# State-space layer with a mixture of experts: one scan and one product for two channel tiles in blocks 0 to 6, with four PSUM banks for states

**Profiler page.** One profiled execution on the slowest core, in us unless ns is written; L12 is line 12 of the kernel. 1 busy time (PEld: TensorE's weight loads), 2 busy tenths in 40 slices (PEclk: granted clock), 3 DMA queues, 4 the chain that ended last, 5 costly groups with the idle time before them and its releaser, 6 DMA issues.

```text
span 1481.5 us, 17683 instructions
## 1 busy us (share of the span) xinstructions
PE 1252.7 (85%) x4966; PEld 917.1 (62%) x4966; DVE 1242.0 (84%) x1547; ACT 893.8 (60%) x1971; POOL 1202.3 (81%) x638
## 2 busy tenths in 40 slices
PE   3765475789988988989998997999989998979987
PEld 2542121577677757866776766775877676746556
DVE  6589885799978998899988997899889988877853
ACT  4543434586757766686767675776757574645531
POOL 0445888898899889987999889998999799987840
PEclk8577877899999999999999998999999999979989
DMA  5765453788598758986797768886889579466641
GB/s 175 260 224 163 144 212 128 244 243 266 169 312 244 230 176 261 292 254 199 210 306 239 233 184 277 248 273 182 260 282 272 176 206 306 143 201 211 202 132 57
DMA packets 153281, 325.82 MB, mean 220 GB/s; under 512 B 21576, under 2 KB 36304, under 8 KB 147808
## 3 DMA queue, kind: packets, MB, share of 16 engines
q1 hardware_dynamic: 133984, 272.91, 55.6%
q0 software_dynamic: 13056, 41.95, 12.2%
q10 hardware_dynamic: 6144, 9.83, 1.8%
HBM read 259.75 MB, written 39.71 MB: 202 GB/s over the span
## 4 chain that ended last, share of the span: by engine, by line
POOL 31%; issue 24%; PE 23%; DVE 7%; ACT 4%; DMA 3%; SPq 1%; POOLq 0%; DVEq 0%; ACTq 0%
PE prod L1056 18%; POOL hxc L778 12%; POOL dbu L767 11%; DVE state L1445 4%; POOL slot_x L754 4%; DMA late<-moe 2%; PE prod L1108 1%; PE prod L1245 1%; POOL hxc L786 1%; PE prod L1246 1%; POOL dtu L806 1%; POOL dt L799 1%; ACT late L1022 1%; ACT state L854 1%; DVE hxc L1413 1%
## 5 line engine op out<-in xcount | busy, mean ns | idle before, releaser
L1445 DVE TENSOR_TENSOR_SCAN state<-state,carry,dbu 128x512 f32<-128x512 f32 x512 | 657.3, 1284 | 115.7 <-ACT state L854 62.9
L767 POOL TENSOR_TENSOR dbu<-dtu,bb 128x1024 f32<-128x1024 f32 x256 | 632.6, 2479 | 36.1 <-DVE state L1445 34.0
L778 POOL TENSOR_TENSOR hxc<-hxc 128x1024 f32<-128x1024 f32 x155 | 379.7, 2450 | 94.3 <-DVE hxc L1413 94.2
L854 ACT ACTIVATE state<-dt,par 128x512 f32<-128x512 f32 x512 | 352.6, 692 | 55.5 <-DVE hxc L1413 40.0
L1413 DVE TENSOR_TENSOR hxc<-state,cb 128x512 f32<-128x512 f32 x512 | 353.4, 690 | 37.2
L1056 PE MATMUL prod<-late 128*128 128x256 f32 x1136 | 279.0, 404 | 48.8 <-DMA late<-moe 27.1
L1056 PEld LDWEIGHTS prod<-late 128*128 128x128 f32 x1136 | 233.8, 209 | 90.0 <-issue 58.7
L1056 PE MATMUL prod<-xsT,late 128*128 128x256 f32 (+1 forms) x1280 | 263.6, 360 | 11.1 <-DVE xc L1468 5.5
L1056 PEld LDWEIGHTS prod<-xsT,late 128*128 128x128 f32 x1280 | 223.4, 193 | 53.3 <-issue 20.7
L1108 PE MATMUL prod<-hxc,ident 128*128 128x512 f32 x212 | 124.2, 720 | 62.9 <-DVE hxc L1413 58.5
L852 ACT COPY carry<-state 128x1 f32<-128x1 f32 x384 | 60.8, 158 | 152.9 <-DVE hxc L1413 145.3
(11 more groups left out here) (167 smaller groups left out, 1282.1 us busy)
## 6 DMA issues: line engine op xcount, KB each, us to landing
bb<-bc_rows SPq DMA_DIRECT2D x256, 256.0 KB, 5.4
cb<-bc_rows SPq DMA_DIRECT2D x256, 256.0 KB, 4.8
late<-moe SPq DMA_DIRECT2D x80, 512.0 KB, 6.0
late<-moe SPq DMA_DIRECT2D x40, 1024.0 KB, 6.6
hxc<-hxc POOLq DMA_DIRECT2D x36, 512.0 KB, 7.4
slot_x<-xc SPq DMA_DIRECT2D x18, 512.0 KB, 5.6
xs<-slot_x SPq DMA_DIRECT2D x31, 256.0 KB, 6.0
slot_y<-ys ACTq DMA_DIRECT2D x31, 256.0 KB, 4.8
```

The source lines that it names most:

```text
L767: nc.gpsimd.tensor_tensor(dbu[:, v % 3, :, :], dtu[:, n % 2, 2 * h:2 * h + 2, :], b, ALU.mult).then_inc(dbu_ready, 1)
L778: nc.gpsimd.tensor_tensor(hxc[:, to, :, :], hxc[:, to, :, :], hxc[:, piece, :, :], ALU.add).then_inc(summed, 1)
L854: nc.scalar.activation(state[:, k % STATES, :], dt[:, (2 * n + h) % 3, k % 2, :], ACT.Exp, scale=par[:, P_ALOG + col(k):P_ALOG + col(k) + ...
L1445: nc.vector.tensor_tensor_scan(state[:, k % STATES, :], state[:, k % STATES, :], dbu[:, v % 3, c, :], carry[:, n % 2, col(k):col(k) + 1], ...
```

**Starting point.**

- median of 3 runs: 1480.68 us (1476.01 to 1481.51)
- profiled execution: 1481.51 us, span 1481.5 us
- busy over the span: PE 1252.7 us (85%), DVE 1242.0 (84%), POOL 1202.3 (81%), ACT 893.8 (60%)
- busy in 100 to 250 us (mostly block 0): PE 84.7 us, DVE 122.5, POOL 112.7, ACT 59.9
- decay, ScalarE, 128x512: x512, 352.6 us, 692 ns each
- idle of DVE ahead of the products: 37.2 us over 512 of them
- dt*u*B, POOL, 128x1024: x256, 632.6 us, 2479 ns each
- sum of two products, POOL, 128x1024: x155, 379.7 us, 2450 ns each
- chain that ended last, by engine: POOL 31%, issue 24%, PE 23%, DVE 7%, ACT 4%, DMA 3%

**Reference program.**

```python
def step(h, ts):
    dt_t, B_t, C_t, u_t = ts
    dA = jnp.exp(dt_t[..., None] * A)
    h = h * dA + (dt_t * u_t)[..., None] * B_t[:, None, :]
    y = jnp.einsum('bds,bs->bd', h, C_t)
    return (h, y)
...
_, ys = jax.lax.scan(step, h0, xs)
y = ys.transpose(1, 0, 2) + xc * D
y = y * jax.nn.silu(z)
return y @ out_proj_w.T
...
xn = _layernorm(x, axis=-1)
s = _L0_attn_ref(xn, ...)
g = _silu(_L0_ffn_ref(xn, ...))
x = x + s * g
```

**Change tried.** In the units of blocks 0 to 6 one scan instruction runs over both tiles, 1024 columns in two neighbouring PSUM banks, and one product instruction covers both. A scan over two tiles has to restart at the second one: ScalarE writes 0 into the decay's first column of tile 1 and, from block 2 on, adds exp(dt*A)*carry to the first column of that tile's new term; these values are prepared for 16 states at once (FD0, FD1). In blocks 0 and 1 the sequences begin and the carry is zero. Units alternate between the state banks 2, 3 and 0, 1, so a decay replaces the unit two before, and one copy takes the carries of both tiles. The fourth bank of the states is handed to matmul results once the wide units are done; until then these have four banks, not five. Block 7 is done tile by tile with three state banks, as before.

```diff
 BANKS = 5
+SHARED = BANKS - 1
 STATES = 3
+WIDE_FROM, WIDE_TO = 0, (NB - 1) * NS * 2
...
+def wide(v):
+    return WIDE_FROM <= v < WIDE_TO
+
+
+ITEMS = [(v, c) for v in range(NV) for c in ((None,) if wide(v) else (0, 1))]
...
+def replaced(q):
+
+    return q - 2 if FIRST_WIDE <= q < FIRST_AFTER + 2 else q - 3
+
+
+def state_banks(q):
+
+    v, c = ITEMS[q]
+    if c is None:
+        return (2, 3) if v % 2 == 0 else (0, 1)
+    return ((q if q < FIRST_WIDE else q - FIRST_AFTER + 2) % STATES,)
 
 
...
+        filled_at = asked.get(key, 2 * NS * key[2] + 4 if key[0] == "Y" else -1)
         until.sort()
-        bank = until.pop(0)[1]
+        may = filled_at >= SHARED_FROM
+        bank = until.pop(next(j for j, e in enumerate(until) if may or e[1] != SHARED))[1]
...
-        state = ctx.enter_context(nc.psum_tensor("state", [P, STATES, BT], F32))
-        prod = ctx.enter_context(nc.psum_tensor("prod", [P, BANKS, BT], F32))
+        state = ctx.enter_context(nc.psum_tensor("state", [P, STATES + 1, BT], F32))
+        prod = ctx.enter_context(nc.psum_tensor("prod", [P, BANKS - 1, BT], F32))
...
-            def decay(k):
-                n, h, s = unit(k // 2)
-                if k % 64 == 0:
-                    act.wait_ge(neg_a_ready, 2)
-                if k % 32 == 0:
-                    act.wait_ge(dt_ready, 2 * n + h + 1)
-                last = k - STATES
-                if last >= 0:
-                    act.wait_ge(hc_ready, last + 1)
-                if 0 <= last < (NB - 2) * BASE_STEP:
-                    b = last // BASE_STEP % 2
-                    nc.scalar.copy(carry[:, b, col(last):col(last) + 1], state[:, k % STATES, BT - 1:BT]).then_inc(carried, 1)
-                    act.wait_ge(carried, last + 1)
-                nc.scalar.activation(state[:, k % STATES, :], dt[:, (2 * n + h) % 3, k % 2, :], ACT.Exp,
-                                     scale=par[:, P_ALOG + col(k):P_ALOG + col(k) + 1]).then_inc(decay_ready, 1)
+            copied = [0, 0]
+
+            def keep_carries(q):
+
+                while copied[0] <= replaced(q):
+                    v, c = ITEMS[copied[0]]
+                    banks = state_banks(copied[0])
+                    copied[0] += 1
+                    n, h, s = unit(v)
+                    if n >= NB - 2:
+                        continue
+                    at = s * DC + 2 * h
+                    if c is None:
+                        nc.scalar.copy(carry[:, n % 2, at:at + 2], state[:, banks[0]:banks[0] + 2, BT - 1]).then_inc(carried, 1)
+                    else:
+                        nc.scalar.copy(carry[:, n % 2, at + c:at + c + 1], state[:, banks[0], BT - 1:BT]).then_inc(carried, 1)
+                    copied[1] += 1
+                    act.wait_ge(carried, copied[1])
+
+            def decay(q, part=None):
+
+                v, c = ITEMS[q]
+                n, h, s = unit(v)
+                banks = state_banks(q)
+                if part != 1:
+                    if s == 0 and (n, h) == (0, 0):
+                        act.wait_ge(neg_a_ready, 2)
+                    if s == 0:
+                        act.wait_ge(dt_ready, 2 * n + h + 1)
+                    if replaced(q) >= 0:
+                        act.wait_ge(hc_ready, replaced(q) + 1)
+                    keep_carries(q)
+                for t in (0, 1) if part is None and c is None else (part if c is None else c,):
+                    at = P_ALOG + s * DC + 2 * h + t
+                    skip = 1 if c is None and t == 1 else 0
+                    last = nc.scalar.activation(state[:, banks[t if c is None else 0], skip:BT], dt[:, (2 * n + h) % 3, t, skip:BT],
+                                                ACT.Exp, scale=par[:, at:at + 1])
+                if c is None and part != 0:
+                    last = nc.scalar.mul(state[:, banks[1], 0:1], eps[:, :], 0.0)
+                    if n >= 2:
+                        act.wait_ge(dbu_ready, v + 1)
+                        if s == 0:
+                            act.wait_ge(restart_ready, 2 * (n - 2) + h + 1)
+                        last = nc.scalar.activation(dbu[:, v % 3, 1, 0:1], dbu[:, v % 3, 1, 0:1], ACT.Identity,
+                                                    bias=restart[:, h, s:s + 1])
+                if part != 0:
+                    last.then_inc(decay_ready, 1)
 
             def do(kind, name, i):
                 if kind == "S" and name == "FIRST":
-                    for k in range(STATES - 1):
-                        decay(k)
+                    decay(0)
                 elif kind == "S":
-                    if i + 2 < AHEAD:
-                        decay(i + 2)
-                    elif AHEAD <= i + 1 < NK:
-                        decay(i + 1)
+                    if i + 1 < NK and not wide((i + 1) // 2):
+                        decay(ITEM[(i + 1) // 2, (i + 1) % 2])
+                    if i < NK - 2 and wide(i // 2 + 1):
+                        decay(ITEM[i // 2 + 1, None], i % 2)
+                elif kind == "A" and name[:2] == "FD":
+                    h = int(name[2])
+                    act.wait_ge(dt_ready, 2 * i + h + 1)
+                    nc.scalar.activation(restart[:, h, :], neg_a.rearrange("p (s c) -> p c s", c=DC)[:, 2 * h + 1, :], ACT.Exp,
+                                         scale=dt[:, (2 * i + h) % 3, 1, 0:1]).then_inc(first_decayed, 1)
...
+                if c is None:
+                    both = cb[:, v % 4, :].rearrange("p (a t) -> p a t", a=1).broadcast_to([P, 2, BT])
+                    nc.vector.tensor_tensor(hxc[:, buf, :, :], state[:, banks[0]:banks[0] + 2, :], both,
+                                            ALU.mult).then_inc(hc_ready, 1)
+                else:
+                    nc.vector.tensor_tensor(hxc[:, buf, c, :], state[:, banks[0], :], cb[:, v % 4, :],
+                                            ALU.mult).then_inc(hc_ready, 1)
+
+            def scan(q):
+
+                v, c = ITEMS[q]
+                n, h, s = unit(v)
+                banks = state_banks(q)
+                if s == 0 and c != 1 and h == 0 and n >= 2:
+                    dve.wait_ge(carried, ITEMS_TO[(n - 1) * 2 * NS - 1])
+                dve.wait_ge(decay_ready, q + 1)
+                dve.wait_ge(dbu_ready, v + 1)
+                at = s * DC + 2 * h + (c or 0)
+                if c is None:
+                    pair = state[:, banks[0]:banks[0] + 2, :].rearrange("p c t -> p (c t)")
+                    fresh = dbu[:, v % 3, :, :].rearrange("p c t -> p (c t)")
+                else:
+                    pair, fresh = state[:, banks[0], :], dbu[:, v % 3, c, :]
+                nc.vector.tensor_tensor_scan(pair, pair, fresh, carry[:, n % 2, at:at + 1], ALU.mult, ALU.add).then_inc(scanned, 1)
+                owed.append(q)
 
...
                     product()
-                    k, v = i, i // 2
-                    n, h, s = unit(v)
-                    c = k % 2
-                    if s == 0 and c == 0 and h == 0 and n >= 2:
-                        dve.wait_ge(carried, (n - 1) * BASE_STEP)
-                    dve.wait_ge(decay_ready, k + 1)
-                    dve.wait_ge(dbu_ready, v + 1)
-                    nc.vector.tensor_tensor_scan(state[:, k % STATES, :], state[:, k % STATES, :], dbu[:, v % 3, c, :],
-                                                 carry[:, n % 2, col(k):col(k) + 1], ALU.mult, ALU.add
-                                                 ).then_inc(scanned, 1)
-                    owed.append(k)
+                    if not wide(i // 2):
+                        scan(ITEM[i // 2, i % 2])
+                    elif i % 2 == 0:
+                        scan(ITEM[i // 2, None])
+                elif kind == "A" and name[:2] == "FD":
+                    h = int(name[2])
+                    dve.wait_ge(carried, ITEMS_TO[(i - 1) * 2 * NS - 1])
+                    dve.wait_ge(first_decayed, 2 * (i - 2) + h + 1)
+                    nc.vector.tensor_tensor(restart[:, h, :], restart[:, h, :],
+                                            carry[:, i % 2, :].rearrange("p (s c) -> p c s", c=DC)[:, 2 * h + 1, :],
+                                            ALU.mult).then_inc(restart_ready, 1)
```

More of the change, by code:

```diff
@@ L58 @@
 STEPS_A = {"LOADX": 0, "XR": 7, "TR0": 11, "TR1": 13, "XD": 40, "BOUT": 42, "DT0": 44, "DT1": 46, "DT2": 48, "DT3": 50,
-           "SPE": 51, "SPL": 52, "DTA0": 53, "DTU0": 55, "DTA1": 64, "DTU1": 68}
+           "SPE": 51, "SPL": 52, "DTA0": 53, "DTU0": 55, "DTA1": 64, "DTU1": 68, "FD0": 58, "FD1": 72}
 for c in range(DC):
@@ L73 @@
 TILES_AT = 44
-AHEAD = 14
 SC_AT, SC_STEPS = 8, 5
@@ L95 @@
         "M1": 4, "M2": 8}
-VECTOR_WORK = ("RO", "CV", "SL", "YE", "Z0", "Z1", "Z2", "Z3", "OU", "RC", "M1", "AD", "FI")
+VECTOR_WORK = ("FD", "RO", "CV", "SL", "YE", "Z0", "Z1", "Z2", "Z3", "OU", "RC", "M1", "AD", "FI")
 BETWEEN = ("CV", "YE", "OU", "M2")
@@ L122 @@
 WHOLE = [r for r in LAST_GROUP if LAST_UNIT[LAST_GROUP[r]] - FIRST_UNIT[FIRST_GROUP[r]] == NS - 1]
+def wide(v):
```

(50 more changed lines are left out.)

**After the run.** Run time went up by 3.7%.

The changed kernel takes 1533.82 us (median of 4 runs, 1532.88 to 1534.50) against 1480.29 us before (median of 4): 1.0373 times as long, 95% interval 1.0352 to 1.0394. It is slower by about 54 us. TensorE is not what got slower: its granted clock was 0.903 in this profile and 0.913 in the one before, and its busy time rose by only 7.5 us, from 1252.7 to 1260.2.

The account below looks back on a forecast made before the run. In the middle no engine alone was the bound: PE, DVE and POOL were each busy 163 to 166 of 180 us. 74 us saved, minus 40 for late decays, minus 18 for PE and POOL, gave 16 us: 1465 us, range 1436 to 1496.

Parts of the forecast that it names:

- The prediction's sum: Whole kernel: 74 us saved on VectorE, minus 40 for late decays, minus 18 for PE and POOL bounds: 16 us, 1465 us.
- what the change adds on ScalarE: Wide units: a 1-column zero and, from block 2, a 1-column addition for one copy less, each near 158 ns.
- The 425 ns that the prediction took as the time of a 256-column product: VectorE products: 690 ns at 512 columns against 425 at 256, so about 160 ns are fixed.
- The lost bank: Matmul results: PE has four PSUM banks instead of five; named without a size of its own.
- 74 us from merged instructions: VectorE, 224 states: one scan and one product fewer each, 58 us, and halved gaps before products, 16 us; at most 74.
- late decays: VectorE waiting for ScalarE: decays come about 1 us later on two-deep states, 39 waits, some 40 us lost.
- work that GpSimd and TensorE bound anyway: Middle of the kernel: PE and POOL leave room of about 14 us in 180; 18 us taken off the saving.
- the idle time ahead of the products: VectorE: the gap of about 0.07 us before each product halves, 16 us more saved.
- The scan's fixed part: VectorE scans: 1284 ns at 512 columns and 691 at 256, so about 98 ns are fixed.
- The case that the prediction named against itself: Whole kernel: two-deep states and lost bank turn ScalarE chores into VectorE stalls, 100 us against 74 saved, 1500 us; slower 0.26.

**Why the prediction was wrong.**

The prediction forecast 1465 us, faster; the kernel takes 1534 us.

**The main cause, and the step that was missing.** The prediction's sum listed what the change adds on ScalarE and never listed what it adds on VectorE: ten products of 128x16, `restart = restart * carry`, both inputs in SBUF. It put them at nothing without a reason. They take 60.9 us, 6.1 us each, and that is what made the kernel slower. With only these ten taken out of the changed kernel, and their work done by a one-column ScalarE instruction that was there already, it went from 1533.8 to 1490.9 us (from 1.0373 to 1.0060 times the kernel before); with only these ten and their small exponentials added to the kernel before, that one rose to 1517.8 us (1.0255). Replaced by a reciprocal of the same tile, at the same place with the same waits, each took 0.25 us and the kernel 1497.2 us. So the price is that of a VectorE instruction with two SBUF inputs beside a busy GpSimd: it is held, that is, it has started and does not end until GpSimd stops. In the traces of the changed kernel and of the kernel before with the ten added, nineteen of the twenty products end within 0.1 us of the end of one of GpSimd's elementwise instructions behind which it pauses or turns to issuing a DMA; the twentieth met an idle GpSimd and took 0.19 us. The scans and the products with C have one input in PSUM, and their mean of 2353 and 1224 ns shows no such hold.

The warning stood in the trace before the change. Two elementwise instructions of 128x256, an addition and a subtraction, ran there beside one and the same GpSimd instruction. VectorE's timeline, then GpSimd's:

```profile
91.89 0.42 DVE L1315 TENSOR_TENSOR xs<-prod,x 128x256 f32<-128x256 f32 x1
...
92.80 1.25 DVE L1317 TENSOR_TENSOR xs<-xs,x 128x256 f32<-128x256 f32 x1
```

```profile
91.38 2.39 POOL L767 TENSOR_TENSOR dbu<-dtu,bb 128x1024 f32<-128x1024 f32 x1 [1.79 <-DVE state L1445]
```

The first reads a PSUM bank (`prod`) and SBUF and took 0.42 us in the middle of it; the second reads SBUF twice and ended at 94.05 us, 0.28 us after GpSimd did. Kind of instruction, shape and neighbour are the same, so the second SBUF input makes the difference. The 425 ns that the prediction took as the time of a 256-column product are those of the first. One 128x320 instruction with both inputs in SBUF took 3051 ns, and another of the same shape 492 ns. The first ran from 205.60 to 208.65 us, beside a GpSimd instruction that lasted from 205.93 to 208.29; the second began at 209.20 us, while GpSimd was issuing a DMA, and was not held. Two lines of VectorE's groups by form of the kernel before:

```profile
L1380 DVE TENSOR_TENSOR x<-x 128x320 f32<-128x320 f32 x1 | 3.1, 3051 | 0.0
...
L1382 DVE TENSOR_TENSOR x<-x 128x320 f32<-128x320 f32 x1 | 0.5, 492 | 0.0
```

The Trainium skill, in "GPSIMD Engine Reference", section 1 Specifications, says that GpSimd's SBUF interfaces are shared with VectorE, with "contention with DVE instructions in a 2-port perf mode or with two SBUF inputs". The traces agree as to the two inputs, and add the size: up to 7.4 us for 16 columns.

**Why so much of it reached the end.** In the changed kernel the hold ends when GpSimd has run out of work, and GpSimd runs out because VectorE stands still. In that kernel's timeline the hold of 7.4 us is followed by 3.76 us in which GpSimd itself waits for the next product, and ScalarE waits 7.18 us for it. Between 250 and 1330 us GpSimd's waits for products rose from 89.5 to 129.5 us, and with the ten taken out they were 85.9. So here 60.9 us of held time cost 43 to 46 us, and 36 us of it (VectorE's busy time in the kernel before with the ten added, 1278.1 against 1242.0) cost 35, while 37 us of ordinary VectorE work was worth 17 (scans and products issued as two again, see below). That the emptied queues are the reason for the higher price is read from these traces and was not tried by itself.

**The lost bank: named, and left out of the sum.** The prediction said that TensorE has four banks instead of five, and gave that no price. With matmul results held to four banks until block 7 and nothing else changed, the kernel before took 1503.1 us against 1482.6, 1.5% more. This alone is larger than the gain that was forecast.

**The three terms that were in the sum: near together, in part by luck.** The prediction had 74 us from merged instructions, less 40 for late decays, less 18 for work that GpSimd and TensorE bound anyway: 16 us. Without the ten products the change takes 1.0060 times the kernel before, and that kernel with four banks 1.0151; the difference, 0.9% or about 13 us, is what merging, late decays and the other engines' bounds leave (7 to 20 us by the two intervals). One by one they were sized less well, and the misses cancelled:

- VectorE's time. Without the ten products its busy time is 1179.0 us, 63 us less than before, and the idle time ahead of the products 30.9 us and not 37.2, so 69 us against the 74 that were said. The scan's fixed part was taken as 98 ns from one 256-column scan; the wide scan shows 2 x 1284 - 2353 = 215 ns. That one scan had both inputs in SBUF, unlike the others, and was a weak yardstick: it took 691 ns beside an idle GpSimd in the trace before and 1364 ns beside a working one in the trace after. The overlap of neighbouring instructions, which was not counted, made up for it.
- What that time is worth. With the merged instructions split again and everything else the same, VectorE had 36.6 us more and the kernel took 1.2% longer, about 17 us (11 to 23): under half, where the prediction had three quarters ahead of the late decays (74 less 18).
- Late decays. VectorE's waits for decays over the span rose from 62.9 us to 83.0 + 24.0 + 11.7 = 118.7 without the ten products, 56 us more where 40 were said. With the two one-column ScalarE instructions of each unit and their wait for GpSimd taken out, the kernel was 0.5% or about 8 us faster, so this part of the delay weighed little. What the two-deep states cost beside that was not measured alone. With scans and products issued as two again on two-deep states the kernel took 1.0176 times the kernel before, and that kernel with four banks 1.0151, a difference within the uncertainty of both.

Step by step from the kernel before to the changed one: +1.5% for the bank, +0.25% for the two-deep arrangement with ScalarE's extra instructions (within the uncertainty), -1.2% for merging, +3.1% for the ten held products, together +3.7%. These are differences along one row of kernels, so they add up by their making, and that is no test of them; what tests the largest is that the ten cost 2.6% when they were added to the kernel before. The case that the prediction named against itself, 1500 us from two-deep states and the lost bank, is in size about what the bank costs alone (its own terms, 100 us of waits against 74 saved, would give 1507); the main part of the loss came from instructions that it did not look at.

**What to carry to other kernels.**

Price every instruction that a diff adds on the busiest engines, the smallest too, and look where its inputs live: here a VectorE instruction with two SBUF inputs beside a GpSimd that was rarely idle waited for GpSimd's next pause, 3.6 to 7.4 us in the changed kernel, and its 16 columns said nothing of its time. The same sum could ride in a one-column ScalarE instruction that was already there. In this kernel, where three engines are each above 85% busy in the middle, 37 us saved on one of them were worth 17; expect a part of a saving there and not the whole. Price a PSUM bank taken from the matmul pipeline as a term of its own: here it was 20.5 us.

**What the runs showed of the hardware.**

A 128x16 float32 product on VectorE with both inputs in SBUF took 189 ns with GpSimd idle and 2.0 to 7.4 us with GpSimd at work. When held, it ended 0.04 to 0.06 us after a GpSimd instruction did, behind one such instruction or behind four in a row; in four cases of the kernel before with the ten added that was where GpSimd turned to issuing a DMA, and in one case there the hold went on through such an issue. A reciprocal of the same tile, with one input, was not held (245 to 254 ns in ten), and neither was a 256-column addition with one input in PSUM (425 ns, against 1250 ns for a 256-column subtraction with both in SBUF beside the same GpSimd instruction). Merging two scans of 512 columns saved 215 ns and merging two products 156 ns, but VectorE's busy time fell by 63 us and not by the 83 us of the groups' sums, as neighbours overlap at their ends: in the changed kernel a product with C ran until 419.25 us and the next instruction started at 419.16. The one-column ScalarE instruction with an SBUF bias took 287 ns, with an SBUF scale as well 380 ns, and the one that writes zero 163 ns.
